# Rotary products from the projection's bank, weight preparation beside the first evictions, transposes ahead of the first load, and new step orders in both halves of a pre-norm block

## The diff under test

Six parts, told in the order of the program:

1. After the constants are ready PE makes `WARM_UP` = 12 transposes of the identity into bank 2, which nobody reads; then the list goes on as before.
2. The copies of W to `wqkv_hi` on ACT stand in the step `turn_x` of the first group instead of `project`, and PE waits for each of the two chunks of `wqkv_lo` where it needs it. On DVE the statistics of the first group now stand ahead of the first `turn_x`.
3. For the first four tiles DVE reads q and k from the projection's PSUM bank with three fused instructions, each of which scales by `rstd` and multiplies: one by the cosines (384 elements), two by the sines (192 elements each). They go to `qkv[t]` and to the unused `probs[1]`. POOL makes the sum. ACT evicts only v of these tiles, and waits for the three products first.
4. The semaphore `first_rot_ready` is gone; the first tiles count in `rot_ready`.
5. `BATCH_PERIODS` is a new table for all four engines.
6. `PERIODS` is a new table for all four engines.

```diff
+WARM_UP = 12
 BATCH_PERIODS = {
     "tensor": [
-        ("scores", -3, 3, 0), ("turn_p", -3, 2, 0), ("turn_p", -3, 2, 1), ("scores", -3, 3, 1),
+        ("scores", -3, 3, 1), ("turn_qk", -2, 0, 0), ("turn_p", -3, 2, 1), ("scores", -3, 3, 2),
...
+        first_rope_b = [probs[1][:, t, 0:3 * HS] for t in range(G)]
...
+                    first = b == g == 0
+                    if first:
+                        pool.wait_ge(first_products, 3 * t + 3)
+                        pool.tensor_tensor(rot[:, t, :], qkv[t][:, 0:3 * HS], first_rope_b[t],
+                                           ALU.add).then_inc(rot_ready, 1)
...
+                    if b == g == 0 and c == DC - 1:
+                        for k in range(DC):
+                            act.wait_ge(wqkv_centred, k + 1)
+                            copy(wqkv_hi[:, k, :], wqkv_f[:, k, :]).then_inc(wqkv_hi_ready, 1)
...
+                    if b == g == 0:
+                        act.wait_ge(first_products, 3 * t + 3)
...
-                    nc.scalar.activation(qkv[t][:], ps[:], ACT.Copy,
+                    first = 3 * HS if b == g == 0 else 0
+                    nc.scalar.activation(qkv[t][:, first:], ps[:, first:], ACT.Copy,
                                          scale=rstd[g][:, t:t + 1]).then_inc(qkv_ready, 1)
...
-                    dve.wait_ge(qkv_ready, t + 1)
-
-                    at_least(dve, first_rot_ready, t)
-                    rope_cos(dve, t, t, first_products)
-                    rope_sin(dve, t, t, first_products)
-                    dve.wait_ge(first_products, 2 * t + 2)
-                    dve.tensor_tensor(rot[:, t, :], rope_a[:], rope_b[:],
-                                      ALU.add).then_inc(first_rot_ready, 1)
+                        dve.wait_ge(rstd_ready, 1)
+                    dve.wait_ge(projected, t + 1)
+                    whole = bank[BANK_OF[("project", 0, (0, t))]]
...
+                    dve.scalar_tensor_tensor(out=out, in0=qk, scalar=rstd[0][:, t:t + 1], in1=cos,
+                                             op0=ALU.mult, op1=ALU.mult).then_inc(first_products, 1)
...
             pe.wait_ge(consts_ready, 3)
+            for t in range(WARM_UP):
+                nc.tensor.transpose(bank[2][:, t % G * P:(t % G + 1) * P], ident[:], ident[:])
...
-                    if b == g == t == 0:
-                        pe.wait_ge(wqkv_ready, DC)
...
                     for c in range(DC):
+                        if b == g == t == 0:
+                            pe.wait_ge(wqkv_ready, c + 1)
...
 PERIODS = {
     "tensor": [
-        ("spread", -4, 2), ("product", -2, 1), ("spread", -3, 1), ("product", -2, 2),
+        ("h2", -3, 0), ("global", -2, 0), ("spread", -4, 2), ("h3", -3, 0), ("global", -2, 1),
```

163 lines of the change are left out of this document (82 added, 81 removed).

## What the kernel has to compute

```python
x = x + attn(layernorm(x), Wq, Wk, Wv, Wo)      # q and k rotated by position (rope)
h = layernorm(x)
gf = global_net(h.mean(axis=1))                 # per batch: two gelu layers, one logit
out = h
for _ in range(3):                              # three cycles
    tf = coupling_net(out)                      # 256 -> 256 -> 128 -> 64 -> 1, exact gelu
    coupling = 0.1 + adaptive_range * (0.7 * gf + 0.3 * tf - 0.5) * 2.0
    out = out + coupling * twist(out)           # twist permutes and negates the four quarters
x = x + out
```

## Baseline

| | us |
|---|---|
| three executions | 811.59, 813.8, 818.97 |
| the profiled execution | 819.09 |
| its span, first to last instruction | 817.1 |
| PE busy | 756.8 (93%) |
| DVE busy | 606.0 (74%) |
| ACT busy | 508.7 (62%) |
| POOL busy | 281.3 (34%) |
| mean granted TensorE clock | 0.959 of full speed |

### Profiler output for the unedited kernel

How to read it: one execution, slowest core, us unless ns; L and a number is a source line. 1 busy time by engine, 2 the same in 40 slices (tenths; PEclk the granted TensorE clock), 3 DMA queues, 4 the chain that set the end, 5 groups by cost and what they waited for, 6 DMA issues and landing times. The chain is left out here.

```text
span 817.1 us, 13720 instructions
## 1 busy us (share of the span) xinstructions
PE 756.8 (93%) x4276; PEld 604.7 (74%) x4276; DVE 606.0 (74%) x1414; ACT 508.7 (62%) x1117; POOL 281.3 (34%) x360
## 2 busy tenths in 40 slices
PE   6699999999999999999999979999999999999952
PEld 4578888888888888888887867677777776676731
DVE  4578777777786786787777873778788788888664
ACT  3476567576566666665765535667667677767642
POOL 2566445454546355364543000112121111222100
PEclk9899999999999999999999998999999999999975
DMA  7000011011011101100100017001000000001001
GB/s 210 1 2 26 27 53 47 6 53 52 15 39 53 53 2 53 53 30 23 53 1 1 1 58 252 1 12 41 27 27 27 26 26 26 28 31 48 26 27 51
DMA packets 34570, 32.43 MB, mean 40 GB/s; under 512 B 3524, under 2 KB 34244, under 8 KB 34500
## 3 DMA queue, kind: packets, MB, share of 16 engines
q1 hardware_dynamic: 34500, 31.56, 12.0%
HBM read 16.88 MB, written 14.68 MB: 39 GB/s over the span
## 5 line engine op out<-in xcount | busy, mean ns | idle before, releaser
L564 DVE TENSOR_TENSOR pT_lo<-bank,pT_hi 128x512 fp32r<-128x512 f32 (+1 forms) x160 | 98.8, 631 | 43.7 <-ACT pT_hi L486 43.6
L666 DVE TENSOR_REDUCE neg_max<-scores_ps 128x1 f32<-128x256 f32 (+7 forms) x128 | 96.3, 752 | 44.8 <-PE scores_ps L800 44.0
L486 ACT ACTIVATE pT_hi<-bank 128x512 fp32r<-128x512 f32 (+1 forms) x160 | 84.9, 554 | 51.1 <-PE bank L821 47.2
L537 ACT ACTIVATE x_all<-scores_ps,neg_max 128x256 f32<-128x256 f32 (+7 forms) x128 | 95.3, 746 | 24.7 <-DVE neg_max L666 23.9
L376 POOL TENSOR_TENSOR rope_a<-x_all,cos_sb 128x384 f32<-128x384 f32 x60 | 60.7, 1011 | 139.2 <-ACT x_all L516 135.6
L1336 PE MATMUL cycle_ps<-h,w_sb 128*128 128x512 f32 x192 | 92.7, 621 | 16.4 <-ACT h L1084 16.4
L821 PE MATMUL bank<-ident,x_all 128*128 128x128 f32 x576 | 83.9, 274 | 3.5 <-DVE pT_lo L564 3.3
L217 POOL TENSOR_TENSOR f_rstd<-f_var_eps,minus_half 128x4 f32<-128x4 f32 x16 | 16.5, 1033 | 199.7 <-DVE f_var_eps L210 199.7
L1336 PEld LDWEIGHTS cycle_ps<-h,w_sb 128*128 128x128 f32 x192 | 36.2, 196 | 62.5 <-ACT h L1084 32.7
L1033 POOL TENSOR_TENSOR h_w<-h,w_sb 128x256 f32<-128x256 f32 x48 | 35.0, 729 | 116.1 <-ACT h L1098 116.1
L821 PEld LDWEIGHTS bank<-ident,x_all 128*128 128x128 f32 x576 | 65.0, 141 | 10.8 <-issue 4.1
(11 more groups left out here) (139 smaller groups left out, 1986.8 us busy)
## 6 DMA issues: line engine op xcount, KB each, us to landing
x_all<-x SPq DMA_DIRECT2D x16, 512.0 KB, 3.9
out<-x_all SPq DMA_DIRECT2D x16, 512.0 KB, 2.9
x<-x_all SPq DMA_DIRECT2D x12, 512.0 KB, 2.9
x_all<-x SPq DMA_DIRECT2D x6, 1024.0 KB, 6.5
x_all<-wqkv SPq DMA_DIRECT2D x1, 512.0 KB, 5.1
sin_sb<-sin_t SPq DMA_DIRECT2D x1, 512.0 KB, 7.0
cos_sb<-cos_t SPq DMA_DIRECT2D x1, 256.0 KB, 5.7
x_all<-wo SPq DMA_DIRECT2D x1, 256.0 KB, 5.4
```

The source lines that it names most:

```text
L486: return nc.scalar.activation(out, in_, ACT.Copy)
L537: nc.scalar.activation(probs[p % 2][:, r, 0:keys], scores_ps[r % 2][:, score_columns(keys)], ACT.Exp, bias=neg_max[:, p * ROWS + r:p * ROW ...
L564: return dve.tensor_tensor(out, whole, hi.bitcast(F32), ALU.subtract)
L666: dve.tensor_reduce(neg_max[:, p * ROWS + r:p * ROWS + r + 1], scores_ps[r % 2][:, score_columns(keys)], AX_X, ALU.max, negate=True).then_ ...
```

## Timing with the edit

The kernel now needs 3.2% less time.

The changed kernel takes 789.16 us (median of four executions, 787.49 to 791.49). The kernel before, run on the same chip, takes 816.38 (811.59 to 818.97). The ratio is 0.968, with a 95% interval of 0.964 to 0.972. On another chip the same pair gives 786.25 and 813.57, ratio 0.965 (0.960 to 0.971). The profiled executions differ by more: the span goes from 817.1 to 786.6, that is by 30.4 where the sum had 21.4.

A forecast was written before the change was run, and what follows sets the result against it. PE, busy 93% of the span, bounds the kernel; gains lie in its waits and low clock outside mid-attention. 819.1 - 7.5 (head) - 9.4 (pairs) - 2.5 (start) - 2 (drain) = 797.7, so 798 us; range 786 to 811, own range 791 to 804.

The forecast's parts named there:

- rival (d): Whole kernel: more than the sum, as the middle's last batch and the pair's floor come too; 789 us, chance 0.10.
- the pairs: Second half, six regular pairs of groups: full clock and fewer waits, 212.4 instead of 221.8 us, -9.4 (bounds 0, -13.9).
- The head: Program start up to the first scores: 7.5 us earlier, bounds 5 and 9.
- The first projection: Program start: projections start at 11.5 us instead of 13.21 and end at 17.4, with PE transposing before x arrives.
- The rotation: First four tiles: reading q and k from PSUM makes rot ready at 19.7 us instead of 26.56; 22.2 with dearer reads.
- the comparison with copying first: First tiles: evicting to SBUF before rotating would give some 20.1 us instead of 19.7, a difference of 0.4 in the sum.
- First scores: End of the opening stretch: 33.59 us minus 7.5, bounds 5 and 9; the shift reaches the end of the program.
- The order of attention: Attention half: the new order is worth nothing while matmuls cover all else; 0, bounds -3 and +6.
- Rival (b): Middle of attention loses its cover: POOL, ACT or DVE late, 1 us for each of six batches; 804 us, chance 0.12.
- the floor of a pair: Second half: PE's busy time in two undisturbed groups, 16.82 + 17.83 = 34.65 us; 35.4 was taken with small waits.
- Start and drain: Second half's beginning and end: transposes fill waits, -2.5 (bounds 0, 4); last groups' mixing interleaved, -2 (bounds +1, -4).
- Rival (c): Second half: DVE becomes the bound, its waits making the kernel slower; about 825 us with 4.2 a group, chance 0.05.

The follow-up runs named there:

- the table's run alone: Kernel before with only the new table of the second half (PERIODS): 795.98 us, ratio 0.979.
- fill: Changed kernel plus transposes nobody reads in PE's waits (head, end of attention, start of second half, last group): 781.86 us, ratio 0.963.
- fill_more: Changed kernel with unread transposes in PE's waits, more of them at the second half's first product and in the last group: 784.56 us, ratio 0.963.

## Looking back

### Why the prediction was right, and where its sizes were off

**The case that came is rival (d).** 789.16 lies below the forecast's own range of 791 to 804. It is the price of (d), which had a chance of 0.10; the whole range of 786 to 811 held it because it took in (d), and the 786.25 on the other chip only just. Both parts of (d) came: attention from the first scores on gave 2.0, and the pairs went to their floor and below it. By the prediction's own test one of its three terms is wrong: the pairs gave 17.1, and the bound was 13.9. The head (6.3, bounds 5 and 9) and the drain (3.3, bounds -1 and 4) stayed within theirs.

**The first projection: right.** Start 11.5 forecast, 11.64 measured, end 17.4 and 17.47. The column sums end at 9.30 instead of 10.35, -1.05 where I chose -1.1, and one chunk of `wqkv_lo` did hide behind matmuls (DVE ends the second at 12.09). No run undoes this part by itself.

**The rotation: right.** A tile's three reads take 1.27 (0.617 and two of 0.406, overlapped) where I had 1.2; POOL's chain sets the end, if only by 0.14 (DVE's last product ends at 18.78, POOL's last sum starts at 18.92); `rot` is ready at 19.92, forecast 19.7. The next projection starts at 22.22, forecast 22. Part of this is luck with the clock: in the two executions whose first projections are at half clock, `rot` is ready at 21.6 and 21.7. The prediction had named 22 as the sign of too cheap a price for the reads, but they take 618 and 409 ns there too. Only the comparison with copying first was wrong: I had put one tile's eviction and operations behind the last projection (20.1), but DVE works through four tiles in a row, and `rot` came at 23.6. Of that, about 1.5 is the half clock of that execution's first projections, which end at 18.9.

**First scores: 27.26 instead of 26.1.** I had taken the rest of the way as 5.8 less what was at half speed, but named no row for whether the clock would be up. It was not: the six matmuls of the next projection took 2.28 from the first start to the last, where the projection behind it takes 1.24. In five executions of this same head code (the changed kernel twice and the three that differ from it only in the second half) the first scores come at 25.35, 25.37, 27.26, 27.69 and 27.79; at half clock are in turn nothing, nothing, the next projection, and twice the first four projections (6.9 us instead of 5.4, again from start to start). The forecast lies between. The Trainium skill, "TensorE: Matmul & The Clock Gate", section "What's actually happening", says that the number of slow matmuls differs from run to run of one kernel; these five agree.

**The order of attention: 0 was wrong, but small.** By the traces it is worth some 1.5 us from the first scores on (2.0 in this execution), in this one at the end of the half, where before had a clock of 0.96 and now has 1.00 from 440 to 477 us. Rival (b), a loss of cover in the middle, did not show in this profile; PE is busy for 329.59 of the 330.00 us that the earlier trace rows give 329.52. It is there in a weak form (last section).

**The pairs: the mechanism was right, the size was not.** The clock's part was forecast as 5.5 and measured 5.4: before, four of the six groups with global took 19.8 where the like one at full clock took 18.47, and now all twelve groups are at full clock, as forecast. The mis-sized term is the waits: I took 35.4 for a pair, 34.65 of it as a floor, and it is 34.1. So the waits gave 17.1 - 5.4 = 11.7 where the forecast had 9.4 - 5.5 = 3.9. The step that failed is "the floor of a pair is 16.82 + 17.83". PE's busy time is no floor: the same steps count 16.82 + 17.83 = 34.65 us as busy before and 16.39 + 17.31 = 33.70 after, both at full clock. The ends of matmuls are modelled in the profile, and while the last one still counts as busy the next weight load can already be waiting. The waits of PEld point to what was hidden there, first before, over the twelve regular groups, then after:

```profile
PEld cycle_ps L1336 <- ACT h L1084: 17.6, 24, 1.3
PEld made_ps L1266 <- DVE x L228: 3.5, 12, 0.6
```

```profile
PEld cycle_ps L1351 <- ACT h L1099: 5.1, 12, 0.6
PEld spread_a_ps L1340 <- DVE state L1246: 7.4, 6, 1.2
```

PE's own row for the gelus has only 4.8 us in that stretch of before; the weight loads have 17.6. All waits of weight loads for other engines come to 26.6 us there and to 16.2 after. The difference, 10.4, is near the 11.7, but a weight load can also wait while PE has work, so that these waits are the whole of it is not shown. The wait at the spread that I had forecast (0.4 in a group without global) is there as forecast, 0.40. What I had named as the reason, h2 of cycle 0 behind the transposes and the spread behind global, was too simple: the first of these moves alone makes the kernel slower (844.78), and so does taking back any one of three from the whole table.

**Start and drain: right, small.** 1.8 and 3.3 instead of 2.5 and 2; in the table's run alone they are 2.7 and 2.5. Stretches at half clock still cost the start 1.5 to 2.4 us (43.7 and 44.6 in two executions, 42.2 in fill).

**The base of the sum.** I made it against the profiled execution, 819.1, and took the median as having no room of its own. Span against span the change brought 30.4, median against median 27.2 and 27.3: the three us between come mostly from the profiled execution of before, which at 819.1 is the slowest of those listed and has the lower clock (see the second half's table alone). Against the median the sum would have been 792.4, nearer, but for the wrong reason, as the term of the pairs shows. Rival (c) is out: DVE is busy for 182 of 204.7 us, 89%, and of PE's waits for it in the pairs only the spread's 2.4 are left.

### What to carry to other kernels

Where each engine works through a fixed list, ask of every step not only what it waits for but which chain it covers; a step that is moved uncovers the old one, and a better order may exist only as several moves at once, of which one alone makes the kernel slower. Take the waits of the weight loads beside those of the matmuls before calling PE's busy time a floor. And look at what PE does just ahead of a stretch at half clock: where it waits there, matmuls that nobody reads may keep the clock up.

### What was not expected

**The new order in attention leaves x's loads no room.** For the second group of a batch, the queue's issue of the load, its first use on DVE and on PE, before and then after:

```profile
112.13 0.39 SPq L418 DMA_DIRECT2D x_all<-x  x1
122.89 0.61 PE L751 MATMUL bank<-ident,x_all 128*128 128x128 f32 x4
117.62 1.39 DVE L609 BATCH_NORM_STATS2 stats<-x_all 128x6 f32<-128x256 f32 x4
```

```profile
109.79 0.39 SPq L420 DMA_DIRECT2D x_all<-x  x1
113.54 0.66 PE L767 MATMUL bank<-ident,x_all 128*128 128x128 f32 x4
113.52 1.41 DVE L615 BATCH_NORM_STATS2 stats<-x_all 128x6 f32<-128x256 f32 x4 [0.61 <-DMA x_all<-x]
```

Before, PE used the tiles 10.8 us after the issue; now it is 3.7, which is about what such a load takes to land (3.9 in the median of 16). In the profiles with the old table no engine waits for these loads. With the new one DVE does in nine of ten, and PE in five of ten, for 0.5 to 2.1 us. In those five it takes 450.1 to 452.8 from the first scores to the second half, in the five where PE does not wait 448.6 to 449.8. The execution of fill_more had most of it, and its attention took 452.8 us instead of 449.4 in fill.

```profile
PE bank L772 <- DMA x_all<-x: 2.1, 2, 1.2
DVE stats L616 <- DMA x_all<-x: 4.3, 3, 1.9
```

That is rival (b) in small, and it goes with a part of the spread between executions of the new kernel. That an order with more room would be faster was not tried.

**Twelve idle transposes ahead of the load are worth less than eight or ten inside a wait.** The first could not be told from nothing in the time; with those in the waits there was no stretch at half clock in the head and at the start of the second half in either execution, and the drain is 1.9 to 3.4 us shorter.
